# Attention with the probabilities laid out in runs of 32, and mask, sign and maximum in one VectorE instruction per head

### What does this kernel compute?

```python
xq, xk = _apply_rope(xq, cos, sin), _apply_rope(xk, cos, sin)
keys = jnp.repeat(xk, N_REP, axis=2)
values = jnp.repeat(xv, N_REP, axis=2)
...
scores = jnp.einsum('bhqd,bhkd->bhqk', xq_t, k_t) / jnp.sqrt(jnp.float32(HEAD_DIM))
mask = jnp.where(q_idx[None, :] > q_idx[:, None], -jnp.inf, 0.0)
scores = scores + mask[None, None, :, :]
attn = jax.nn.softmax(scores.astype(jnp.float32), axis=-1)
out = jnp.einsum('bhqk,bhkd->bhqd', attn, v_t)
...
return out @ wo
```

### Which lines change?

The mask is no longer a matmul. VectorE's maximum becomes one instruction per head, which adds a bf16 mask to the scores, multiplies by -1, writes the result back in its place in PSUM and takes its row minimum; the exponential then has a scale of -1. The exponential's output, where neighbouring columns went to four places far apart, now keeps runs of 32 columns together; the keys' order in the transposed probabilities changes with it, and the copy of V ahead of its transposition picks its columns in the matching order. Scaling the output walks its operands in another order, and the inverses on all partitions have one buffer instead of two. VectorE counts one semaphore up in each unit. All order lists are replaced by others.

```diff
-INV_BUFS = 2
+INV_BUFS = 1
...
     ("VectorE", "body"): """
-        R1 S6 S7 C3 C4 P5 D6 R2 R3 O1 C5 D7 V1 S8 W0 S9 D8 D9 S10 S11 O2 W1 D10 D11 S12 W2 R4 S13 S14 D12
...
+        S8 R3 O1 S9 S10 W0 D8 D9 D10 O2 S11 W1 D11 S12 S13 D12 W2 R4 O3 S14 D13 S15 D14 D15 S16 S17 D16 W3
...
-        causal_b = sb("causal_b", [P, P], BF16)
+        mask_b = sb("mask_b", [P, SEQ], BF16)
...
             def score(banks, g, u, nxt):
...
-                        nc.tensor.matmul(to, qT_lo[:, h, q_rows], kT_hi[:, c0:c1], start=False, stop=c1 < width)
-
-                    last = nc.tensor.matmul(ps_s[:, s, at + t * P:at + width], eye_b[:, 0, :], causal_b[:, :],
-                                            start=False, stop=True)
+                        last = nc.tensor.matmul(to, qT_lo[:, h, q_rows], kT_hi[:, c0:c1], start=False, stop=True)
...
             def copy_vT(banks, g, half, nxt):
...
-                nc.scalar.copy(rope_a[:, n % 2, HALF:2 * HALF], ps_s[:, banks["P", n][0], BANK:2 * BANK]).then_inc(vT_copied, 1)
+                to = rope_a[:, n % 2, HALF:2 * HALF].rearrange("d (i k c) -> d i k c", i=KT, c=QUADS)
+                src = ps_s[:, banks["P", n][0], BANK:2 * BANK].rearrange("d (i c k) -> d i k c", i=KT, c=QUADS)
+                nc.scalar.copy(to, src).then_inc(vT_copied, 1)
...
             def exponentials(banks, g, u, nxt):
...
-                act.wait_ge(max_done, NU * G + u + 1)
-                to = prob_unit(u).rearrange("p (c h j k) -> p h j k c", c=QUADS, h=heads, k=QUAD)
+                act.wait_ge(max_done, HU * G + heads_before(u))
+                to = prob_unit(u).rearrange("p (c h j k) -> p h j c k", c=QUADS, h=heads, k=QUAD)
...
-                    src = ps_s[:, s, at:at + (t + 1) * P].rearrange("p (j k c) -> p j k c", c=QUADS, k=QUAD)
-                    nc.scalar.activation(to[:, i], src, ACT.Exp, bias=neg_max[:, c:c + 1],
+                    src = ps_s[:, s, at:at + (t + 1) * P].rearrange("p (j c k) -> p j c k", c=QUADS, k=QUAD)
+                    nc.scalar.activation(to[:, i], src, ACT.Exp, bias=neg_max[:, c:c + 1], scale=-1.0,
                                          accum_out=row_sum[:, c:c + 1]).then_inc(exp_done, 1)
...
             def row_max(banks, g, u, nxt):
...
+                dve.sem_inc(dve_turns, 1)
                 bank = ps_s[:, banks["S", u][0], :]
-                c = (REP * t + h0) % 16
-                if heads > 1:
-                    src = bank[:, 0:heads * apart(u)].rearrange("p (h k) -> p h k", h=heads)[:, :, 0:(t + 1) * P]
-                else:
-                    src = bank[:, scores_at(t):scores_at(t) + (t + 1) * P]
-                nc.vector.tensor_reduce(neg_max[:, c:c + heads], src, AX.X, ALU.max, negate=True).then_inc(max_done, 1)
+                for i in range(heads):
+                    c, at, width = (REP * t + h0 + i) % 16, i * apart(u) + scores_at(t), (t + 1) * P
+                    scores = bank[:, at:at + width]
+                    nc.vector.tensor_tensor_reduce(scores, scores, mask_b[:, SEQ - width:SEQ], -1.0, 3.0e38, ALU.add, ALU.min,
+                                                   neg_max[:, c:c + 1]).then_inc(max_done, 1)
...
             def scale_out(g, t, nxt):
...
-                src = ps_o[:, t % OUT_BANKS, :].rearrange("p (a h q) -> p h a q", a=QUADS, h=REP)
-                inv = inv_b[:, t % INV_BUFS, :].rearrange("p (a q h) -> p h a q", a=QUADS, h=REP)
-                nc.vector.tensor_tensor(o_sb[:, :].rearrange("p (h a q) -> p h a q", a=QUADS, h=REP), src, inv,
-                                        ALU.mult).then_inc(o_scaled, 1)
+                to = o_sb[:, :].rearrange("p (h a q) -> p a h q", a=QUADS, h=REP)
+                src = ps_o[:, t % OUT_BANKS, :].rearrange("p (a h q) -> p a h q", a=QUADS, h=REP)
+                inv = inv_b[:, t % INV_BUFS, :].rearrange("p (a q h) -> p a h q", a=QUADS, h=REP)
+                nc.vector.tensor_tensor(to, src, inv, ALU.mult).then_inc(o_scaled, 1)
```

More of the change, by code:

```diff
@@ L79 @@
     ("TensorE", "first"): """
-        N0' N1' N2' N3' N4' N5' P0' N6' P1' N7' P2' P3' S0' U0' S1' S2' S3' P4' S4' S5' O0' S6'""",
+        N0' N1' N2' N3' N4' N5' P0' N6' P1' N7' P2' U0' P3' S0' P4' S1' S2' S3' S4' S5' P5' S6' U1' S7' O0'
+        O1' O2' S8' S9' S10'""",
     ("TensorE", "body"): """
-        S7 P5 O1 O2 U1 W0 O3 S8 S9 O4 S10 S11 O5 W1 O6 S12 S13 W2 S14 O7 O8 O9 S15 S16 S17 O10 O11 W3 O12
-        O13 O14 S18 S19 P0' O15 O16 S20 S21 O17 S22 O18 O19 O20 S23 P1' O21 W4 O22 O23 O24 P2' O25 O26 O27
@@ L84 @@
-        P3' O28 S0' U0' O29 O30 O31 W5 S1' S2' O32 S3' P4' O33 O34 O35 W6 S4' S5' O0' W7 S6'""",
+        W0 O3 O4 O5 S11 W1 S12 O6 S13 O7 O8 W2 O9 S14 S15 S16 O10 O11 S17 W3 O12 S18 O13 O14 S19 P0' S20 O15
+        O16 S21 O17 S22 O18 O19 O20 S23 P1' O21 O22 W4 O23 O24 P2' O25 O26 O27 P3' O28 S0' O29 U0' O30 O31
+        W5 P4' S1' O32 O33 S2' W6 S3' O34 O35 S4' S5' P5' W7 S6' U1' O0' S7' O1' O2' S8' S9' S10'""",
     ("TensorE", "last"): """
-        P5 O1 S7 U1 O2 O3 S8 S9 S10 S11 W0 S12 O4 O5 W1 S13 S14 O6 O7 W2 S15 O8 O9 S16 X0 O10 O11 O12 O13
@@ L87 @@
-        O14 S17 S18 S19 W3 X1 S20 S21 S22 O15 O16 O17 O18 S23 W4 O19 O20 X2 O21 O22 O23 O24 O25 X3 O26 O27
-        W5 G0 W6 O28 O29 G1 H0 H1 G2 O30 O31 O32 O33 O34 O35 G3 H2 W7 G4 H3 H4 G5 G6 H5 H6 G7 H7""",
+        W0 S11 O3 S12 O4 O5 W1 O6 S13 O7 O8 S14 O9 X0 W2 S15 S16 S17 O10 S18 S19 W3 X1 O11 O12 O13 O14 O15
+        S20 S21 S22 S23 X2 O16 O17 O18 W4 O19 O20 O21 O22 O23 O24 O25 G0 X3 W5 O26 O27 G1 O28 O29 H0 G2 O30
+        O31 W6 O32 G3 O33 O34 O35 H1 W7 H2 G4 H3 H4 G5 G6 H5 H6 G7 H7""",
@@ L89 @@
     ("ScalarE", "first"): """
-        K0' K1' N0' N1' K2' N2' K3' N3' N4' L0' N5' N6' C0' N7' U0' C1' C2' V0' S0' S1' S2' S3' C3' E0' S4'
-        S5' O0'""",
+        K0' K1' N0' K2' N1' N2' K3' N3' L0' N4' N5' N6' N7' C0' L1' U0' C1' V0' C2' S0' C3' S1' S2' S3' L2'
+        C4' L3' S4' E0' S5' U1' E1' E2' V1' C5' S6' O0' S7' E3'""",
     ("ScalarE", "body"): """
-        L1 C4 E1 E2 S6 L2 L3 U1 S7 E3 E4 C5 V1 E5 K0' S8 O1 S9 E6 S10 E7 O2 E8 K1' S11 E9 K2' S12 S13 E10
-        E11 S14 E12 O3 E13 E14 S15 K3' S16 S17 S18 E15 E16 E17 E18 S19 E19 E20 S20 S21 O4 E21 S22 E22 E23
@@ L95 @@
-        E24 S23 O5 E25 E26 E27 C0' U0' E28 C1' C2' E29 E30 E31 E32 E33 V0' S0' S1' O6 S2' E34 E35 S3' E0'
-        C3' O7 S4' S5' L0' O0'""",
+        E4 E5 S8 S9 O1 E6 S10 E7 E8 K0' O2 S11 E9 K1' S12 S13 E10 E11 O3 S14 E12 E13 E14 S15 K2' K3' S16 S17
+        S18 E15 E16 S19 E17 E18 O4 E19 E20 S20 S21 E21 E22 E23 S22 E24 E25 E26 C0' E27 S23 O5 C1' C2' E28
+        E29 E30 U0' E31 V0' E32 E33 O6 C3' E34 S0' E35 S1' S2' S3' O7 E0' S4' S5' C4' E1' E2' U1' L0' L1'
+        C5' V1' S6' O0' L2' S7' L3' E3'""",
@@ L97 @@
     ("ScalarE", "last"): """
[L98 to L101, removed]
+        E4 E5 S8 S9 O1 O2 S10 E6 E7 E8 E9 S11 S12 X0 S13 b0 S14 E10 E11 O3 S15 S16 S17 E12 E13 E14 X1 S18
@@ L102 @@
+        E15 S19 E16 O4 b1 E17 E18 S20 S21 E19 E20 S22 E21 b2 E22 b3 X2 d0 E23 E24 E25 S23 d1 E26 O5 E27 E28
+        E29 E30 X3 b4 d2 G0 E31 O6 G1 E32 d3 E33 E34 b5 E35 d4 b6 O7 d5 G2 f0 G3 b7 f1 G4 f2 d6 G5 d7 f3 f4
+        G6 G7 f5 f6 f7""",
     ("VectorE", "first"): """
-        A0' A1' A2' A3' B0' B1' B2' A4' A5' B3' N0' N1' B4' N2' B5' N3' N4' A6' A7' B6' B7' N5' I0' P0' N6'
-        P1' N7' C0' P2' C1' C2' P3' V0' S0' S1' S2' R0' S3' D0' D1' D2' P4' S4' D3' S5' O0' D4' D5'""",
+        A0' A1' A2' A3' B0' B1' B2' A4' A5' B3' B4' B5' N0' N1' N2' N3' A6' A7' B6' B7' N4' I0' N5' P0' N6'
@@ L105 @@
+        P1' C0' N7' P2' C1' C2' V0' P3' S0' D0' P4' S1' S2' S3' D1' C3' D2' R0' S4' D3' C4' S5' R1' D4' P5'
+        D5' S6' R2' S7' O0' V1' C5' D6' D7'""",
     ("VectorE", "body"): """
-        R1 S6 S7 C3 C4 P5 D6 R2 R3 O1 C5 D7 V1 S8 W0 S9 D8 D9 S10 S11 O2 W1 D10 D11 S12 W2 R4 S13 S14 D12
-        D13 O3 S15 S16 D14 D15 S17 R5 D16 D17 S18 S19 O4 D18 P0' R6 S20 D19 W3 S21 S22 D20 D21 O5 S23 P1'
-        D22 D23 R7 C0' W4 P2' C1' O6 C2' P3' V0' S0' S1' D0' W5 S2' S3' D1' R0' D2' D3' P4' O7 S4' W6 S5'
@@ L109 @@
-        D4' O0' D5' W7""",
+        S8 R3 O1 S9 S10 W0 D8 D9 D10 O2 S11 W1 D11 S12 S13 D12 W2 R4 O3 S14 D13 S15 D14 D15 S16 S17 D16 W3
+        S18 D17 D18 S19 O4 R5 R6 D19 P0' S20 S21 S22 S23 D20 O5 P1' D21 D22 D23 C0' P2' W4 C1' C2' R7 O6 P3'
+        V0' W5 S0' C3' D0' S1' P4' S2' D1' S3' D2' W6 O7 D3' S4' S5' R0' R1' D4' D5' P5' R2' C4' S6' V1' O0'
+        S7' C5' D6' W7 D7'""",
     ("VectorE", "last"): """
-        R1 R2 S6 C3 C4 D6 P5 S7 O1 C5 V1 S8 D7 S9 S10 D8 D9 S11 R3 W0 a0 S12 O2 D10 Z0 c0 W1 a1 D11 S13 S14
@@ L112 @@
-        D12 Y0 R4 O3 W2 S15 S16 a2 D13 D14 Y1 X0 c1 D15 D16 S17 S18 S19 c2 W3 a3 D17 X1 D18 O4 D19 S20 R5 R6
-        S21 S22 Y2 S23 D20 O5 W4 D21 Y3 D22 D23 d0 O6 c3 a4 X2 W5 d1 R7 X3 W6 c4 a5 a6 d2 c5 e0 c6 d3 e1 O7
-        d4 W7 a7 e2 d5 e3 c7 d6 e4 d7 e5 e6 e7""",
+        S8 S9 O1 R3 D8 S10 W0 D9 Z0 O2 Y0 S11 D10 S12 S13 W1 D11 a0 S14 O3 R4 X0 D12 D13 W2 c0 a1 S15 S16
```

(35 more changed lines are left out.)

### Where does the old version spend its time?

The page is one execution under the profiler, slowest core; times in us unless marked ns, Lnnn a source line. Parts: engine busy times, 40 slices in busy tenths (PEclk is TensorE's granted clock), DMA queues, the critical chain, the costliest instruction groups (busy, mean ns, idle before and its releaser), DMA issues.

```text
span 1083.1 us, 16532 instructions
## 1 busy us (share of the span) xinstructions
PE 966.8 (89%) x4528; PEld 760.1 (70%) x4528; DVE 801.8 (74%) x1022; ACT 643.2 (59%) x1053; POOL 741.3 (68%) x574
## 2 busy tenths in 40 slices
PE   3898899999999999899999999999999998766773
PEld 2777678777877777777877787777777776544553
DVE  6777576868677776777686858776777768979885
ACT  3257664777467755776477746775677646546332
POOL 5446676876866685867687686768586766556765
PEclk9989999999999999999999999999999999989897
DMA  5036551555146542665156514653366517333201
GB/s 189 1 84 159 140 145 37 139 160 150 44 114 171 138 96 64 169 153 138 40 143 161 142 44 120 169 144 86 74 166 154 129 45 205 107 87 83 58 20 59
DMA packets 152521, 122.52 MB, mean 113 GB/s; under 512 B 33584, under 2 KB 132144, under 8 KB 152496
## 3 DMA queue, kind: packets, MB, share of 16 engines
q1 hardware_dynamic: 152496, 122.23, 43.9%
HBM read 44.43 MB, written 2.23 MB: 43 GB/s over the span
## 4 chain that ended last, share of the span: by engine, by line
POOL 38%; issue 33%; DVE 11%; PE 11%; DMA 3%; SPq 2%; ACT 2%; POOLq 1%; DVEq 0%; ACTq 0%
POOL pT L862 22%; POOL rope_a L857 6%; POOL oT_lo L867 4%; POOL wqkv_lo L846 3%; PE ps_s L575 3%; PE ps_r L632 2%; POOL wo_lo L850 2%; DVE rounded L1054 2%; SPq L470 1%; DVE prob L1014 1%; DVE neg_max L1010 1%; DVE stats L935 1%; PE ps_s L661 1%; PE ps_s L600 1%; DMA pT<-prob 1%
## 5 line engine op out<-in xcount | busy, mean ns | idle before, releaser
L862 POOL TENSOR_TENSOR pT<-pT,pT_hi 128x512 fp32r<-128x512 f32 x288 | 389.0, 1373 | 179.6 <-ACT pT_hi L764 178.6
L754 ACT ACTIVATE prob<-ps_s,neg_max 128x128 f32<-128x128 f32 (+7 forms) x256 | 325.0, 1318 | 102.1 <-DVE neg_max L1010 84.0
L764 ACT CAST pT_hi<-pT 128x512 fp32r<-128x512 f32 x288 | 171.9, 619 | 149.9 <-PE ps_o L619 119.2
L1014 DVE STREAM_TRANSPOSE prob<-prob 128x768 f32<-128x768 f32 (+4 forms) x192 | 184.4, 969 | 67.6 <-ACT prob L754 67.0
L1010 DVE TENSOR_REDUCE neg_max<-ps_s 128x2 f32<-128x256 f32 (+5 forms) x192 | 177.8, 942 | 37.4 <-PE ps_s L604 36.7
L600 PE MATMUL ps_s<-kT_hi,qT_hi 128*128 128x512 f32 (+3 forms) x384 | 145.7, 379 | 24.3 <-ACT prob L754 19.7
L617 PE MATMUL ps_o<-pT_hi,v_hi 128*128 128x512 f32 x288 | 126.1, 438 | 28.9 <-DVE o_sb L1029 19.3
L867 POOL TENSOR_TENSOR oT_lo<-o_sb,oT_hi 128x512 fp32r<-128x512 f32 x64 | 90.3, 1411 | 79.3 <-ACT oT_hi L770 79.3
L602 PE MATMUL ps_s<-kT_hi,qT_lo 128*128 128x512 f32 (+3 forms) x384 | 134.3, 350 | 0.0
L601 PE MATMUL ps_s<-kT_lo,qT_hi 128*128 128x512 f32 (+3 forms) x384 | 134.3, 350 | 0.0
L575 PE MATMUL ps_s<-xT_hi,wqkv_hi 128*128 128x512 f32 x384 | 124.6, 406 | 0.0
(11 more groups left out here) (95 smaller groups left out, 1627.5 us busy)
## 6 DMA issues: line engine op xcount, KB each, us to landing
pT<-prob SPq DMA_DIRECT2D x192, 128.0 KB, 2.7
pT<-prob SPq DMA_DIRECT2D x192, 96.0 KB, 2.4
inv_b<-inverses SPq DMA_DIRECT2D x64, 256.0 KB, 3.6
pT<-prob SPq DMA_DIRECT2D x128, 112.0 KB, 2.5
pT<-prob SPq DMA_DIRECT2D x128, 80.0 KB, 2.2
stage<-in_L_attn_wq_dram SPq DMA_DIRECT2D x32, 256.0 KB, 3.0
stage<-in_L_attn_wo_dram SPq DMA_DIRECT2D x64, 128.0 KB, 2.6
pT<-prob SPq DMA_DIRECT2D x64, 64.0 KB, 2.1
```

Source lines behind the costliest of these rows:

```text
L754: nc.scalar.activation(to[:, i], src, ACT.Exp, bias=neg_max[:, c:c + 1], accum_out=row_sum[:, c:c + 1]).then_inc(exp_done, 1)
L764: nc.scalar.copy(by_quad(pT_hi[:, b % HI_BUFS, :]), pT_block(b).bitcast(F32)).then_inc(pT_hi_done, 1)
L862: nc.gpsimd.tensor_tensor(block, block.bitcast(F32), by_quad(pT_hi[:, b % HI_BUFS, :]).bitcast(F32), ALU.subtract).then_inc(pT_lo_done, 1)
L1014: nc.vector.transpose(prob_unit(u), prob_unit(u)).then_inc(prob_turned, 1)
```

### How long did it take before?

| | before |
|---|---|
| time, median of 3 runs | 1081.81 us |
| profiled execution | 1084.87 us, span 1083.1 us |
| TensorE busy | 966.8 us (89%) |
| VectorE busy | 801.8 us (74%) |
| GpSimd busy | 741.3 us (68%) |
| ScalarE busy | 643.2 us (59%) |
| granted TensorE clock, mean | 0.969 of full speed |

### What happened to the run time?

Slower: a run takes 1.4% more time than it did.

The changed kernel takes 1096.87 us (median of 4 runs, 1095.76 to 1097.45) against 1081.73 us for the kernel before (now the median of 4 runs): 1.0137 times as long, 95% interval 1.0118 to 1.0155. Its profiled execution took 1095.76 us, with a span of 1094.0 us.

What follows compares the result with a forecast made beforehand. The prediction took TensorE to bound the seven repeated groups (115.98 of 120 us busy); 6.5 us saved in each, about nothing in the last, gave 1081.8 - 46 = 1036 us, range 1014 to 1066.

Steps and rivals of the forecast that it cites:

- the sum: Whole kernel: 6.5 us saved in each of seven repeated groups, about nothing in the last; 1081.8 - 46 = 1036 us.
- Those waits lie mostly beside the matmuls: VectorE's scaling of the output: its 36.5 us of waits on the inverses mostly run alongside TensorE's matmuls.
- The prediction's suspect: VectorE's scaling of the output: with one buffer, its 36.5 us of waits on the inverses may grow longer.
- The bounds of 30 to 60 us: TensorE: removing 256 mask matmuls saves between 30 and 60 us, all on the path while TensorE is the limit.
- VectorE's price: VectorE's maxima rise from 22 to about 24 to 27 us a group; VectorE, about 92 us, stays below TensorE.
- The prediction's rival: VectorE's fused instruction at 1068 ns for 512 columns: maxima 38 us a group, time about 1095 us; slower had chance 0.09.
- ScalarE's saving: ScalarE's exponentials in runs of 32: some 0.6 us less per head, 19 us a group, off the bounding engine.

### Why was the prediction wrong?

The forecast was 1036 us, 46 less than before; the kernel takes 1096.87 us, 1.37% more. The main cause of the slower kernel is the new order lists. Put into the kernel before by themselves, they cost 2.03% (1107.74 us against 1084.99). The new instructions on the old lists, with two buffers of inverses, gain 1.04% (1072.96 us); the same kernel on the new lists takes 1096.57 us. Multiplied, the two give 1.0097, and the whole change measured 1.0137 (1.0118 to 1.0155), within the uncertainty of the parts. The lists are not all of the miss: without them the gain is 12 us and not 46, so more than half of the 61 us between forecast and result is the price of the mask matmuls, and the rest the lists.

- **The order lists had no term in the sum.** The prediction priced the instructions and said nothing of their order. In the new DMA list the storing and the loading of tile 3's inverses, and the loading of tile 0's, each stand behind eight transfers of probabilities, 5.1 us of queue time; tile 3's reciprocals were ready 12.5 us before they were stored. The old list has the load of tile 3 behind sixteen, but its store ahead of them, and issues the load 1.0 us ahead of the tile's last products; the new one issues it 2.4 us behind them. TensorE then waits about 3.5 us twice in each pass of the loop for the scaling. Moving these three transfers ahead in the queue's list, and nothing else, took the kernel from 1096.87 to 1085.07 us, and the wait for the scaling from 34.8 to 10.0 us in 600. That is about half of what the lists cost. The other half is not explained by a run. By the trace, with the three transfers moved, TensorE still waits longer for the low parts of the probabilities, for the rotary products and for the low keys than on the old lists, and a pass is 118.33 us against 115.83. No run isolates which of the remaining changes in the lists does that, or whether the single buffer, which this run kept, has a part in it. Nor is the queue's order all that the lists change: without the new instructions they cost about as much, with TensorE's wait for the scaling at only 14.4 us in 600.
- **"Those waits lie mostly beside the matmuls" did not hold.** The prediction put a longer wait for the inverses at next to nothing. VectorE's wait for the inverses grew from 36.5 to 69.8 us, and TensorE's for the scaling behind it from 10.0 to 34.8 us in 600 us of the loop. The prediction's suspect was the single buffer; with a second buffer and everything else as changed the kernel still takes 1096.57 us. In the changed kernel it was the place in the queue, not the buffer.
- **The mask matmuls were priced by the length of their rows.** The sum took 6.5 us for each of seven groups (30 to 60 us for all 256 matmuls), from a mean row of 236 ns, all of it on the path. But rows of matmuls overlap: where it was looked at, the next one started 40 ns later. TensorE's busy time falls by only 0.074 us for each, 2.4 us a pass, and 1.3 of it becomes idle time. The kernel before without these matmuls takes 1074.01 us against 1082.04, a gain of 8 us. The bounds of 30 to 60 us do not hold it. The Trainium skill, "Perfetto Trace Analysis", warns in its opening that matmul busy time is a poor measure of how close a kernel is to its limit, because matmuls are pipelined; the trace agrees, with 0.39 us rows that start 0.23 us apart.
- **VectorE's price was a little low.** The fused maximum with its read-out takes 28.0 us a group, forecast 24 to 27, and was 22. A pass with all the new instructions on the old lists takes 115.83 us, and one of the kernel before without its mask matmuls 115.86: the longer maxima and the shorter exponentials together changed nothing that can be measured. No run has one without the other, so that each is worth nothing by itself is not shown. The prediction's rival, a fused instruction as slow as the scaling of the output, gave about 1095 us, and that time was almost met, but by luck: the mechanism needed some 2.1 ns a column, and the fused instruction takes 1239 ns for 1024.
- **ScalarE's saving was right in size.** The exponentials fell from 1318 to 739 ns, 0.58 us each for 0.6 forecast. By the traces TensorE did wait a little for the slow ones: 6.1 us in 600 without the mask matmuls, and 0.5 us with all the new instructions. But its wait for the scaling rose from 10.9 to 14.9 us, and the pass stayed as long.

### What carries over to other kernels?

Where a change comes with a new order of work, the order needs a term of its own in the sum: look for the small transfers that something waits for (here the store of 2 KB of reciprocals and its load), count the queue time of the transfers that the list puts ahead of them, and ask when their data were ready and when their reader needs them. Price a removed matmul by the distance from start to start in the timeline, or by the busy time of the engine, not by the length of its row. Even where an engine shows 97% busy, taking work from it can shorten the pass by less than the work, since part turns into waiting: here 1.1 us of 2.4.

### What did the runs show of the hardware?

- TensorE's granted clock was 1.00 in 4.5 us of matmuls without a gap, and 0.50 (1.2 GHz) in the 2.7 us behind a wait of 3.35 us, with matmuls 0.43 us apart. The length of the wait alone did not decide it: in the same loop 2.88 us was followed by 0.50, and 2.98 and 3.04 us by 1.00. After a wait of 1.70 us in the kernel before it had stayed at 1.00.
- The instruction that adds the mask, negates, writes back to PSUM and takes the minimum runs at 1239 ns for 1024 columns and 311 for 128, about 1.04 ns a column, close to the plain maximum's 1204 for 1024. It is followed by a separate read of its result, 136 ns, 34.7 us in 256 of them. The Trainium skill, "VectorE: DVE Perf Modes", section "Two Vector instructions with no wait between them", says that an operation that writes out its accumulator is two instructions; the trace shows both.
- Writing the exponentials in runs of 32 instead of single elements far apart took 1114 ns for 1024 columns instead of 2136.
